# Graph layers on one core: maxima in two operations, and the heads and first sums of the attention layers rearranged

**Profile.** The page is one execution under the profiler, slowest core; times in us unless marked ns, Lnnn a source line. Parts: engine busy times, 40 slices in busy tenths (PEclk is TensorE's granted clock), DMA queues, the critical chain, the costliest instruction groups (busy, mean ns, idle before and its releaser), DMA issues.

```text
span 2176.2 us, 49853 instructions
## 1 busy us (share of the span) xinstructions
PE 1633.7 (75%) x20347; PEld 1242.4 (57%) x20389; DVE 1610.1 (74%) x3984; ACT 1056.7 (49%) x2129; POOL 1492.4 (69%) x1366
## 2 busy tenths in 40 slices
PE   3979678877788586887788586886788767874586
PEld 2435547556567466576476465675475655663475
DVE  4897787868877777867877778777878688775554
ACT  3233555535645456535555447534555356433563
POOL 4787776777777777777687777777767777770000
PEclk7989789977989598987899688996889779895797
DMA  6355321333223332333212331233212321220000
GB/s 213 104 188 195 89 69 45 76 92 87 56 55 86 81 78 52 67 99 87 54 45 78 88 87 52 60 88 88 70 48 76 91 77 46 55 57 9 1 3 11
DMA packets 93175, 163.52 MB, mean 75 GB/s; under 512 B 25618, under 2 KB 59028, under 8 KB 90900
## 3 DMA queue, kind: packets, MB, share of 16 engines
q0 software_dynamic: 43264, 88.69, 17.6%
q1 hardware_dynamic: 49684, 71.65, 10.0%
HBM read 139.27 MB, written 20.97 MB: 74 GB/s over the span
## 4 chain that ended last, share of the span: by engine, by line
PE 31%; DVE 28%; POOL 18%; issue 10%; ACT 9%; DMA 2%; SPq 1%; DVEq 0%; POOLq 0%; ACTq 0%
POOL gathered L468 18%; PE ps_acc L1479 8%; ACT edges L1092 3%; PE ps_acc L1303 3%; PE ps_s L1276 3%; PE ps_x L1403 3%; DVE edges L701 3%; DVE edges L704 3%; PE ps_acc L1393 3%; PE ps_acc L1487 3%; DVE part L773 2%; PE ps_s L1303 2%; DVE edges L713 2%; DVE gathered L586 2%; DVE edges L715 2%
## 5 line engine op out<-in xcount | busy, mean ns | idle before, releaser
L468 POOL DMA_INDIRECT gathered<-h_table,index x1352 | 1489.9, 1102 | 471.7 <-issue 409.3
L1479 PE MATMUL ps_acc<-part,edges 128*128 128x129 bf16 x6144 | 420.3, 230 | 138.3 <-DVE edges L704 137.8
L1479 PEld LDWEIGHTS ps_acc<-part,edges 128*128 128x128 bf16 x6144 | 387.7, 102 | 162.2 <-issue 101.1
L1487 PE MATMUL ps_acc<-part,edges 128*128 128x66 bf16 x6144 | 308.1, 198 | 91.4 <-DVE edges L713 84.7
L1158 ACT ACTIVATE cols<-ps_acc,t_neg 128x33 f32<-128x33 f32 (+1 forms) x384 | 126.9, 337 | 498.1 <-PE ps_acc L1479 325.4
L1487 PEld LDWEIGHTS ps_acc<-part,edges 128*128 128x128 bf16 x6144 | 272.1, 101 | 109.3 <-DVE aggT L635 65.4
L1492 PE MATMUL ps_acc<-npart,mask 128*128 128x66 bf16 x3072 | 273.6, 201 | 0.0
L1092 ACT ACTIVATE edges<-ps_x,s_steep 128x1024 bf16<-128x1024 f32 x224 | 235.8, 1119 | 74.6 <-PE ps_x L1403 67.6
L1303 PE MATMUL ps_s<-edges,h_part 128*128 128x512 bf16 x651 | 162.4, 411 | 18.0 <-DVE aggT L632 14.8
L586 DVE TENSOR_TENSOR gathered<-gathered 128x1408 f32<-128x1408 f32 (+3 forms) x128 | 150.9, 1179 | 30.6 <-DMA gathered<-h_table,index 28.4
L713 DVE TENSOR_TENSOR edges<-edges,mask 128x1024 bf16<-128x1024 bf16 x224 | 144.5, 690 | 36.6 <-ACT edges L1092 30.0
(11 more groups left out here) (160 smaller groups left out, 2784.2 us busy)
## 6 DMA issues: line engine op xcount, KB each, us to landing
adj_in<-in_adj_dram SPq DMA_DIRECT2D x64, 512.0 KB
gathered<-h_table,index POOLq DMA_INDIRECT x1352
h_table<-edges SPq DMA_DIRECT2D x16, 1024.0 KB, 6.4
edges<-in_x_dram SPq DMA_DIRECT2D x8, 512.0 KB, 5.1
x_next<-h_table SPq DMA_DIRECT2D x32, 128.0 KB
h<-h_table SPq DMA_DIRECT2D x32, 128.0 KB
x_next<-in_x_dram SPq DMA_DIRECT2D x8, 512.0 KB
out_dram<-xc SPq DMA_DIRECT2D x16, 256.0 KB, 2.6
```

The lines of the kernel that those rows point to most:

```text
L468: nc.gpsimd.indirect_dma_start(out=gathered[:, t % SLOTS, k * C:(k + 1) * C], out_offset=None, in_=rows, in_offset=bass.IndirectOffsetOnAx ...
L1479: ins = nc.tensor.matmul(acc[:, side * D1:(side + 1) * D1], edges[:, 2 * side, j, t * P:(t + 1) * P], part[:, k, at:at + D1], start=(j == ...
L1487: nc.tensor.matmul(acc[:, g * 2 * D1:(g + 1) * 2 * D1], edges[:, g0 + g, j, t * P:(t + 1) * P], part[:, k, at:at + 2 * D1], start=(j == g ...
```

**Timings so far.**

| | before |
|---|---|
| median of 3 runs | 2178.84 us (2177.77 to 2185.17) |
| profiled execution, its own time | 2178.25 us |
| its span | 2176.2 us |
| TensorE busy | 1633.7 us (75%) |
| VectorE busy | 1610.1 us (74%) |
| ScalarE busy | 1056.7 us (49%) |
| GpSimd busy | 1492.4 us (69%) |
| granted TensorE clock, mean | 0.839 of full |
| line 724 (bias add, once a graph), first and last start | 302.3 and 2044.2 us |
| line 724, one | 1.33 us |
| line 590 (maximum over rows), 6 rows and 4 rows | 1.48 us and 1.03 us |
| line 715 (edges by VectorE alone), one, 32 of them | 1.27 us |
| line 713 (edges with ScalarE's part), one | 0.69 us |

**Reference program.**

```python
def layer0(A, X, W, b):                       # S = 25
    scores = where(A != 0, -arange(N), -inf)
    vals, idx = top_k(scores, 25)             # the 25 lowest neighbours
    feats = where(valid, X[idx], -inf)
    agg = feats.max(axis=2)                   # with 0 too where degree <= 25
    return relu(concat([X, agg]) @ W + b)

def attend(h, adj, W, a1, a2, b=0):           # layers 1, 3; layer 2 per head of 32, with b
    wh = h @ W + b
    e = leaky_relu((wh @ a1)[:, None] + (wh @ a2)[None, :], 0.2)
    e = where(adj > 0, e, -9e15)
    return softmax(e) @ wh                    # layer 1 then applies elu

for layer in (layer0, layer1, layer2, layer3):
    x = x + layer(relu(layernorm(x)))
```

**Modification.** The maximum over 22 rows was two pair steps (22 to 11 to 6 rows) and a reduction over 6; it becomes one pair step and a reduction over 11 (first graph: 15 to 8 and a reduction over 8). The maximum of tile 1 and the list of tile 5 change places around the head of layer 2. The number of gathered rows can now be given for each half; both halves keep 22. In the heads, VectorE's bias add of layer 2 becomes a second matmul of one row; the exponentials of s2 come ahead of the first rough edges and wait only for their own input; the spread of s1 over the partitions is cut in two around the spread of the maximum; two rough tiles, instead of four, come ahead of the parts; and all 8 tiles of layer 2's first head are made by ScalarE and VectorE together (4 of them were VectorE's alone). The first two sums (i = 0 and 1) are made side by side: each source tile j goes into both before the next j is waited for.

```diff
-    ALONE = T // 2
+    ALONE = T
...
-    LISTS = {(1, 0): 3, (1, 6): 4, (2, -1): 5, (2, 11): 6, (3, -1): 7, (3, 6): 8}
-    MAXIMA = {(1, 2): 0, (2, 0): 1, (2, 3): 2, (2, 7): 3, (2, 14): 4, (3, 1): 5, (3, 7): 6}
+    LISTS = {(1, 0): 3, (1, 6): 4, (2, 0): 5, (2, 11): 6, (3, -1): 7, (3, 6): 8}
+    MAXIMA = {(1, 2): 0, (2, -1): 1, (2, 3): 2, (2, 7): 3, (2, 14): 4, (3, 1): 5, (3, 7): 6}
...
-                left = FIRST_0 if is_first(b) else FIRST
-                for _ in range(2):
-                    pairs = left // 2
-                    step(nc.vector.tensor_tensor(rows[:, 0:pairs, :], rows[:, 0:pairs, :], rows[:, left - pairs:left, :],
-                                                 ALU.max))
-                    step.settle()
-                    left -= pairs
+                pairs = rows_of(b, t) // 2
+                left = rows_of(b, t) - pairs
+                step(nc.vector.tensor_tensor(rows[:, 0:pairs, :], rows[:, 0:pairs, :], rows[:, left:left + pairs, :],
+                                             ALU.max))
+                step.settle()
                 nc.vector.tensor_reduce(agg[:, t % (T // 2), :], rows[:, 0:left, :].rearrange("p k c -> p c k"),
                                         AX.X, ALU.max).then_inc(gather_free, 1)
...
-                if layer == 2:
-                    step(nc.vector.tensor_tensor(wh[:, :, :], wh[:, :, :],
-                                                 b2_all[:, :].unsqueeze(1).to_broadcast([P, T, C + 3 * H]), ALU.add))
-                    step.settle()
...
-                act.wait_ge(steep_ready, b * 3 + layer)
                 k = G0[layer]
-                rough_edges(b, k, range(0, 2))
-                act.wait_ge(exp_in_ready, b * 6 + 2 * layer)
+                act.wait_ge(exp_in_ready, b * 6 + 2 * layer - 1)
                 nc.scalar.activation(f1[:, 0:HT], s2_rel[:, 0:HT], ACT.Exp)
                 nc.scalar.activation(f2[:, 0:HT], s2_rel[:, 0:HT], ACT.Exp, scale=SLOPE)\
                   .then_inc(exp_ready, 1)
-                rough_edges(b, k, range(2, 4))
+                act.wait_ge(steep_ready, b * 3 + layer)
+                rough_edges(b, k, range(0, 2))
...
+                rough_edges(b, k, range(2, T if shared(k, T - 1) else ALONE))
                 if layer == 2:
                     rough_edges(b, k + 1, range(T))
-                else:
-                    rough_edges(b, k, range(4, T))
...
-                    nc.tensor.matmul(ps_w[t % 2][:, 0:WW], hT[:, t * P:(t + 1) * P], wr[layer][:, :],
-                                     start=True, stop=True).then_inc(wh_ps, 1)
+                    ins = nc.tensor.matmul(ps_w[t % 2][:, 0:WW], hT[:, t * P:(t + 1) * P], wr[layer][:, :],
+                                           start=True, stop=(layer != 2))
+                    if layer == 2:
+                        ins = nc.tensor.matmul(ps_w[t % 2][:, 0:WW], one[0:1, 0:1].to_broadcast([1, P]), b2_all[0:1, :],
+                                               start=False, stop=True)
+                    ins.then_inc(wh_ps, 1)
...
-                for g in range(min(H, 2)):
-                    if more and g:
-
-                        pe.wait_ge(unit_used, units(b + 1, 1))
-                    spread_s1(g)
                 pe.wait_ge(top_ready, m + 1)
                 nc.tensor.transpose(ps_small[0:H, 0:P], top_s2[:, 0:H], ident[:, :]).then_inc(top_turned, 1)
+                spread_s1(0, (0,))
                 pe.wait_ge(top_diag_ready, m + 1)
                 nc.tensor.matmul(ps_small[:, 0:H], one[0:H, 0:1].to_broadcast([H, P]), top_diag[0:H, 0:H], start=True, stop=True)\
                   .then_inc(top_spread, 1)
+                spread_s1(0, (1,))
+                if layer == 2:
+                    if more:
+
+                        pe.wait_ge(unit_used, units(b + 1, 1))
+                    spread_s1(1)
...
                     for j in range(T):
                         if i == 0 and j % TC == 0:
                             pe.wait_ge(nparts_ready, b * (3 * CH) + CH * (layer - 1) + j // TC + 1)
-                        if t == 0:
-
-                            pe.wait_ge(edges_ready, b * (NG * T) + (G0[layer] + g0 + HG - 1) * T + j + 1)
...
+                        if i % T == 0:
+
+                            pe.wait_ge(edges_ready, b * (NG * T) + (G0[layer] + i // T * HG + HG - 1) * T + j + 1)
+                        for q in ((0, 1), ())[i] if i < 2 else (i,):
+                            ins = sum_edges(q, j)
+                            if j == T - 1:
+                                ins.then_inc(acc_ready, 1)
```

More of the change, by code:

```diff
@@ L16 @@
 S = 25
-FIRST = 22
+FIRSTS = (22, 22)
 FIRST_0 = 15
@@ L52, in graph_layers @@
     SETS = 2 ** QUAD
+    FIRST = max(FIRSTS)
     KV = 8 * ((FIRST + 7) // 8)
@@ L56, in graph_layers @@
     RANKED = float(N)
-    NP = S - FIRST
-    NU = 2 * NP
+    NPS = [S - n for n in FIRSTS]
+    NU = sum(NPS)
     NP_0 = S - FIRST_0
@@ L123, in units, with selected, half_of, rows_of @@
         return n if is_first(b) else b * NU + NU_0 - NU + n
+    def selected(b, half):
+        return NP_0 if is_first(b) else NPS[half]
+    def half_of(b, u):
+        return int(u >= selected(b, 0))
+    def rows_of(b, t):
+        return FIRST_0 if is_first(b) else FIRSTS[t // (T // 2)]
     def fetched(b, t):
[L127 to L130, removed]
+        return 16 * sum(rows_of(q, r) for q in range(b + 1) for r in range(t % SLOTS, T, SLOTS) if q < b or r <= t)
     table = nc.dram_tensor("h0_table", (B * ROWS, C), F32).ap()
@@ L245, in one_hot @@
         def one_hot(b, half, u):
-            return one_hots_0[u % 2] if is_first(b) else one_hots[half][:, u % 2, :, :]
+            return one_hots_0[u % 2] if is_first(b) else one_hots[half][:, (u - half * NPS[0]) % 2, :, :]
         def s1_row(k):
@@ L466, in gather @@
                 pool.wait_ge(gather_free, b * T + t + (t < 2))
-                for k in range(FIRST_0 if b == 0 else FIRST):
+                for k in range(rows_of(b, t)):
                     nc.gpsimd.indirect_dma_start(
@@ L615, in pick @@
             def pick(b, u):
-                n = NP_0 if is_first(b) else NP
-                half, k = u // n, S - n + u % n
+                half = half_of(b, u)
+                n, q = selected(b, half), u - half * selected(b, 0)
+                k = S - n + q
                 dve.wait_ge(rank_kept, 2 * (b * T + 4 * half + 4))
-                if u % n >= 2 or (is_first(b) and u >= 2):
+                if q >= 2 or (is_first(b) and u >= 2):
                     dve.wait_ge(unit_ps, units(b, u - 1))
@@ L625, in fold @@
             def fold(b, u):
-                n = NP_0 if is_first(b) else NP
-                half = u // n
+                half = half_of(b, u)
                 at = slice(half * 512, (half + 1) * 512)
                 dve.wait_ge(unit_ps, units(b, u + 1))
-                if u % n == 0:
+                if u == half * selected(b, 0):
                     ins = nc.vector.tensor_copy(aggT[:, at], unit_bank(b, u))
@@ L640, in join @@
                 at = slice(half * 512, (half + 1) * 512)
-                n = NP_0 if is_first(b) else NP
-                dve.wait_ge(unit_used, units(b, (half + 1) * n))
+                dve.wait_ge(unit_used, units(b, sum(selected(b, q) for q in range(half + 1))))
                 dve.wait_ge(agg_ps, 2 * b + half + 1)
@@ L746, in attention @@
                 if layer == 2:
+                    dve.wait_ge(exp_in_ready, b * 6 + 2 * layer)
                     step(nc.vector.tensor_scalar(f2n[:, 0:HT], f2[:, 0:HT], -1.0, None, ALU.mult))
@@ L768, in attention @@
                 if more and layer == 3:
-                    fold(b + 1, NP)
+                    fold(b + 1, NPS[0])
                 for c in range(CH):
@@ L1061, in keep_rank @@
                     act.wait_ge(mask_ready, (b - 1) * (T // 2) + t // 2 + 1)
-                    act.wait_ge(one_hot_ready, NP_0 if b == 1 and t < T // 2
-                                else units(b - 1, (t // 4 + 1) * NP) if b > 1
-                                else NU_0)
+                    act.wait_ge(one_hot_ready, units(b - 1, sum(selected(b - 1, q) for q in range(t // 4 + 1))))
                 nc.scalar.activation(ranks[:, t // 4, 2 * r:2 * r + 2, t % 4 * P:(t % 4 + 2) * P],
@@ L1071, in part_high @@
                 if not (b == 0):
-                    act.wait_ge(unit_ps, units(b - 1, NU) if b > 1 else NU_0)
+                    act.wait_ge(unit_ps, units(b - 1, NU_0 if b == 1 else NU))
                 nc.scalar.activation(h0_part[:, 0], x_next[:, :, :], ACT.Copy).then_inc(part_hi, 1)
@@ L1132, in attention @@
                       .then_inc(hi_ready, 1)
+                act.wait_ge(exp_in_ready, b * 6 + 2 * layer)
                 nc.scalar.activation(e1[:, 0:HT], t_neg[:, 0:HT], ACT.Exp, scale=1.0 - SLOPE)
@@ L1294, in unit @@
             def unit(b, u):
-                half = u // (NP_0 if is_first(b) else NP)
+                half = half_of(b, u)
```

(41 more changed lines are left out.)

**Estimate beforehand.** GpSimd's gather queue and the chain of layers 1 to 3 were both to bound the kernel; seven batches saving 75 to 85 us, the last about 15, less a tenth, gave near 2090 us, 8 in 10 between 2050 and 2140.

**After the run.** New time over old: 0.9776, so faster.

The kernel after takes 2131.62 us (median; 2130.15 to 2132.69), the kernel before 2179.09 us: a ratio of 0.9776, 95% interval 0.9757 to 0.9796, or 47.5 us less. The profiled execution spans 2128.3 us, against 2176.2.

The account below looks back on a forecast made before the run.

Parts of the forecast that it names:

- the sum: Forecast total: seven batches give 75 to 85 us, the last about 15, a tenth off for new waits: near 2090 us.
- the layers' chain: Layers 1, 2 and 3, about 249 us a batch beside the gathers; to shorten by 15 to 18, to about 233.
- a gain needs both to shrink: Before the last batch, GpSimd's queue of gathers and the chain of layers both set the pace, so both must shorten.
- the queue: GpSimd's queue of gathers, nearly full until near 1965 us; to shrink by about 85 us and set the pace near 238.
- The swap removes most of the queue's 38.5 us of waits: Tile 1's maximum before the layer 2 head removes most of GpSimd's 38.5 us of waiting for a finished maximum.
- Dropping the second pair step gives the queue 45 to 50 us: In the maxima, dropping the 0.82 us second step saves GpSimd's gathers about 0.8 us for each of 64 maxima.
- the gather under the pair steps ends just as they do: Reading of one profile row: that gather ends with both steps at 1333.8 us, taking 1.81; the reduction stretches none.
- The added bias matmuls cost roughly what the removed add saved: In layer 2, moving the bias from VectorE's add to TensorE's matmuls was to be about even for the chain.
- The second sum moves into the waits for edges, about 3 us a head: In layers 1 and 3, the second destination tile's 48 matmuls (3.60 us) fill edge waits, saving some 3 us a head.
- The exponentials no longer behind the rough edges, about 3 us a head: In layers 1 and 3, they no longer follow the first-row spread (3.43) and rough edges (2.12, 2.01): some 3 us a head.
- ScalarE's 14 rough tiles in a row as the danger: Layer 2's head, over 1 us each; with longer reductions, 2 us a batch more on the chain means 2195 us; slower 0.05.
- layer 2, which was to gain about as much as a layer 1 head: Layer 2's head was to save about as much as layers 1 and 3, some 3 + 3 us a head.

**Why the prediction came out on the right side, with half the gain.**

The time went the way that was forecast, into the range (2131.6 us in 2050 to 2140), but the gain was 47.5 us and not 89. That it lies in the range, 8 us from its slow end, is luck with the width of the range: two steps of the sum failed and others were mis-sized.

**Main cause.** Before, two things of the same length set the turn of about 250.5 us: the layers' chain, and a loop in which GpSimd waited for tile 1's maximum (behind layer 2's head), then gathered four tiles, and the next turn waited for the last of them. Tile 1's maximum ahead of that head (the swap) opens the loop, the rest shortens the chain, and neither gives much alone: the swap alone in the kernel before took 2173.3 us (6.8 less), all of the change without the swap 2165.1 (about 14 less), both 2131.6 (47.5 less). That a gain needs both to shrink was said, and held. After it the chain sets the turn: with 21 rows gathered instead of 22, 80.5 us less for the queue, the time was 2130.9 us, and GpSimd waited 90.5 us for maxima instead of none. The gain is half of the forecast because that chain fell by only 4.7 us a turn where 15 to 18 were expected, and the largest single reason is the bias of layer 2 moved to TensorE: with it on VectorE again the kernel took 2110.9 us, 20.7 less.

**The swap removes most of the queue's 38.5 us of waits: right.** They are 0 after, and with the swap taken back they are 50.8 us and the kernel takes 33.5 us more. What it costs the chain was put at nothing and was 1 to 2 us a turn: with the swap alone in the kernel before, layer 3's first sum started 200.4 us into the turn instead of 199.0 (means of seven turns).

**Dropping the second pair step gives the queue 45 to 50 us: wrong.** The step that failed is the reading of one row, "the gather under the pair steps ends just as they do". It ends 2.43 us after the first step's start, with a second step (as before), with a reduction behind it, and with two steps put back. That 2.43 and the two steps' 2.47 nearly agree is chance. GpSimd's busy time fell by 6.6 us in all (1489.9 to 1483.3 us for the gathers), less than it differs among the kernels with the same 22 rows (1465.3 to 1489.9). What the prediction took as the price, VectorE's longer reduction (2.57 us measured, an estimated 2.6), was all that was left: with two steps put back the kernel took 2123.9 us, 7.7 less. The Trainium skill's "SBUF — State Buffer", section "Who interferes with whom", says that a VectorE instruction with two SBUF inputs contends with a GpSimd instruction that reads SBUF, that such contention is an exclusive lock, and that on trn2 `tensor_reduce` never contends. The traces agree: a gather that begins under the first step ends 0.8 us after that step's end (834.29 to 835.10 us), and under the reduction gathers take 0.94 us. The same section reports of a probe in which `tensor_tensor` did not stall a DMA; for these gathers that doesn't hold, as 0.94 us became 2.23.

**The added bias matmuls cost roughly what the removed add saved: wrong, and the largest miss in the chain.** With the bias on VectorE again, layer 2's largest s2 starts 5.3 us earlier in the turn (76.57 against 81.86), the last turn is 4.0 us shorter and the kernel takes 2110.9 us, 20.7 less. The add cost 1.33 us. A matmul of one row costs as much as one of 128 rows: 128 bias instructions took 43.9 us, the wh ones 43.5, and TensorE's busy time rose by 44. In the second half of wh, which the head waits for, four tiles take 6.50 us with them; without them they take 2.84 us at the same granted clock of 0.50, and 1.95 where the clock was 0.94 to 1.00. So 3.66 us there are the added matmuls and up to 0.89 us the clock.

**The second sum moves into the waits for edges, about 3 us a head: right for layers 1 and 3.** No run took this part back alone; the last turn, with nothing beside it, shows it. There, from layer 3's first sum to the end, it was 25.7 us before (199.41 - 173.68) and 22.6 after (193.32 - 170.71). From layer 1's first sum to layer 2's wh it was 33.2 us before (67.34 - 34.18) and 30.3 with the bias on VectorE (63.69 - 33.42), where layer 2's wh itself takes as long as before (9.05 us from its first matmul to its last copy).

**The exponentials no longer behind the rough edges, about 3 us a head: mis-sized.** The exponentials of layer 1 do start 1.7 us earlier (12.99 against 14.66 us of the turn), but two rough tiles (2.12 us) still stand ahead of the first bf16 part on ScalarE, and these wait for the spread of s1, which is still on the chain and now stands partly behind the maximum: it ends 7.60 us after the start of the head's last wh matmuls instead of 5.84. So the part starts only 0.46 us earlier (16.39 against 16.85), and the first sum 0.8 us (33.56 against 34.34).

**ScalarE's 14 rough tiles in a row as the danger: wrong sign.** With four of the eight edge tiles by VectorE alone again the kernel took 19.6 us more. VectorE was the limit there: four tiles by it alone are 4.84 us on the chain, against 0.69 each with ScalarE's part.

**The sum.** The chain was to fall by 15 to 18 us a batch and fell by 4.7 (250.51 to 245.78); in the last turn by 6.1. The bias is 4.0 of what is missing there; the rest is the heads, in which the first bf16 part stayed behind two rough tiles, and layer 2, which was to gain about as much as a layer 1 head (6 us) and from its largest s2 to layer 3's wh gained 2.7 (80.1 to 77.4). The queue was to set the pace near 238 us and did not set it. It does, at about 243, once the bias is off TensorE.

**What to carry to other kernels.**

When two loops of the same length share a turn, judge a change by both: either half of this one looked nearly worthless alone (7 and 14 us) and together they gave 47.5. Before a stretch is put down to an instruction beside it, look at three or four such stretches and measure from each possible cause's start and end; two lengths that agree in one row prove nothing. A bias added through a one-row fp32 matmul per tile is paid like a full matmul each time, in front of a head that waits for it; where the other engine adds all tiles at once in 1.3 us, that is the cheaper place.

**What the runs showed of the hardware.**

- A gather of 0.94 us that starts 0.02 us or more after an fp32 pair step (128x1408, both inputs in SBUF, 1.62 us) and beside it ends 2.42 to 2.47 us after that step's start, each time, in the kernels before and after: it is 2.4 us long where it starts right behind the step's start and 1.23 where it starts 1.2 us into it. A second step of 0.82 us makes no difference, and a reduction (2.57 us) holds no gather.
- The reduction with its rows strided costs 1.48 us over 6 rows and 2.57 over 11: 1.09 us for five more rows, against 0.82 us for the pair step that removes them.
- A one-row fp32 matmul with 140 columns takes as long as one with 128 rows, 435 against 434 ns in the mean, and at either clock (330 against 322 ns at 0.98, 517 against 521 at 0.50).
- Four tiles of wh take 1.95 us at a granted clock near 1.0 and 2.84 at 0.50 (1.2 GHz); with a bias matmul behind each they ran at 0.50 for all eight graphs and took 6.50. The clock is 0.50 there in half of the graphs without them too, so the bias matmuls aren't its only cause, and what in TensorE's work before made it fall isn't settled by these runs.
